# Moving y's normalisation from VectorE to ScalarE in a fixed-point selective-scan block

## The chip, the cores and the metric

The kernel runs on one core of a Trainium2 chip. The metric is the device time of one execution in microseconds (us). Five engines work side by side, each through a program of its own, and wait for each other on semaphores: TensorE (PE, with its weight loads shown apart as PEld), VectorE (DVE), ScalarE (ACT), GpSimd (POOL) and SyncE (SP), which here issues DMAs. Everything is fp32.

## The reference

Input is `x` of 2 batches x 1024 tokens x 128 channels. The block is a layer norm with modulation, an attention-like part, a residual, and then a mixture-of-experts part with 12 experts. The attention-like part is a selective scan whose inputs depend on its own output; it is solved by 8 damped steps and evaluated once more:

```
def fp_step(y_prev):
    x_tilde = (x - y_prev) @ W_mix.T + y_prev
    bc = _shift1(y_prev) @ W_bc.T
    Bt = bc_normalize(B0 + bc[..., :16]);  Ct = bc_normalize(C0 + bc[..., 16:])
    y = _selective_scan(x_tilde, delta, A, Bt, Ct, D)
    return layer_norm(y)          # ln_gamma * (y - mean) * rsqrt(var + EPS) + ln_beta
y_star = fori_loop(0, 8, lambda i, y: y + 0.99 * (fp_step(y) - y), 0)
y = fp_step(y_star)
z2 = z + _shift1(y) @ W_zy.T
return silu(z2) * y @ W_out.T
```

The scan has 256 channels x 16 states: `h = exp(dt * A) * h + (dt * u) * b`, then `y = sum over states of h * c, + D * u`.

## The kernel before

Time is cut into 4 chunks of 256 tokens. Within a chunk all 9 evaluations (`EV`) are done for both batches, 18 units of work, before the next chunk starts; the state at a chunk's end is kept for each evaluation. The 256 x 16 scans of a unit are 32 tiles of 128 partitions x 256 time steps. A *slot* is the time of one unit's 32 scans. The first slot and the last slot of a chunk are written out, the 16 between them are a loop of 8 turns with two slots each (batch 1, then batch 0). While batch b's unit is scanned, the *chain* of the other batch runs: its last output is reduced, normalised and turned into the inputs of its next unit. The order on every engine is written out by hand.

What each engine does in a slot:

- ScalarE (`slot`, `form`, `c_tiles`, `c_out`): 32 passes `v_times_b` that make `U` = v times B, in eight halves `h` of four passes; the copies of the reduced y out of PSUM (`yTs`); the square root `sd` of the variance; the damped old y (`gy`); for the next unit the Relu `ssf` and Sqrt `sdb` of the norms of B and C, then `Bn`, `cexp` and `crep`.
- TensorE (`slot`): for each of eight groups `g` of four tiles, `inputs(u, g)` transposes `U` into the PSUM ring `ups` (two halves of two tiles each), and `reduce(u, g)` sums POOL's products over the states into `yps`. `start_y` puts D * u there first. Steps of the chain are called at places `(g, part)`: part 0 between the halves of `inputs`, part 1 behind `inputs`, part 2 behind the reduction. `back_y` transposes y so that tokens lie on partitions, `forth_n` transposes the normalised y back, `mix_x` and `mix_y` form the next unit's mixed x and its B and C, `rep_c` transposes C for `crep`.
- VectorE (`scans`): 32 scans, one per tile. Steps of the chain are called after the scan of the tile whose number is their place: `stats` (bn-stats of y from PSUM), `aggregate`, `normalise`, `update` (damped new y), `bc_copy`, `bc_square`, `bc_sum` (sum, square and row sums for B and C), `inverse` (the reciprocal `rn`), `v_mixed` (v), `xd_in` (xD).
- POOL (`multiply`): the product of each group's four scans with C, and a copy of the last states.

The places before are these, the numbers for VectorE being tiles and those for TensorE `(g, part)`:

```
P_BACK, P_FORTH, P_MIX, P_REP = ((1, 2), (3, 1), (4, 1), (7, 0))
D_STATS, D_AGGR, D_NORM, D_UPDATE, D_COPY, D_SQUARE, D_SUM, D_INVERSE, D_INPUTS, D_DX = \
    (7, 8, 9, 12, 14, 14, 14, 18, 18, 22)
A_C, A_END, A_COPY, A_ROOT, A_NORM = (2, 4, 4, 5, 6)
```

VectorE's `normalise` waits for ScalarE's square root, takes the reciprocal, waits for it, and then makes the normalised y in two instructions of 128 x 256 from PSUM (one for each 128 tokens). ScalarE goes on with its halves of `U` meanwhile. At a chunk's end the last two units have no update; ScalarE's `y_final` writes y, and the next chunk's projections, its softplus (a polynomial on VectorE) and its decays (Exp on ScalarE) are made around the last and first slots. After the four chunks the experts' part follows; nothing of it is changed.

Of the kernel before, what the change touches and what calls it, by code (L numbers as in the profile page):

```python
# [19 lines left out]
ACT = mybir.ActivationFunctionType  # L20
# [3 lines left out]
DI, NS, RK = 256, 16, 8  # L24
T = 256
NC = L // T
NT = T // 128
# [3 lines left out]
EPS = 1e-5  # L31
# [14 lines left out]

P_BACK, P_FORTH, P_MIX, P_REP = ((1, 2), (3, 1), (4, 1), (7, 0))

D_STATS, D_AGGR, D_NORM, D_UPDATE, D_COPY, D_SQUARE, D_SUM, D_INVERSE, D_INPUTS, D_DX = \
    (7, 8, 9, 12, 14, 14, 14, 18, 18, 22)


A_C, A_END, A_COPY, A_ROOT, A_NORM = (2, 4, 4, 5, 6)
# [11 lines left out]
def adaln_block_kernel(nc, hidden, WinT, WxT, Wdt9, AlogS, WbcT, WzyT, WmixT, chanT, WoutT,  # L67
                       Ws1, bs1T, Ws2, bs2, We1, be1T, We2, be2, Wr, br, cT, wmod, consts, out):
    ctx = ExitStack()
    with ctx:  # L70
        def sb(name, shape, dt=F32):
            return ctx.enter_context(nc.sbuf_tensor(name, shape, dt))

        def ps(name, shape):
            return ctx.enter_context(nc.psum_tensor(name, shape, F32))

        def sem(name):
            return ctx.enter_context(nc.semaphore(name))
# [56 lines left out]
        mv = sb("mv", [128, NTT, 2])  # L135
        sd = sb("sd", [128, NTT])
        rs = sb("rs", [128, NTT])
        nrm = sb("nrm", [128, NT, DI])
        gy = sb("gy", [128, 2, T])
        xmid = sb("xmid", [128, NC, NTT, DM])  # L140
# [3 lines left out]
        mm = ps("mm", [128, 2, 512])  # L144
# [17 lines left out]
        quarter = sem("quarter"); quarter_d = sem("quarter_d"); quarter_p = sem("quarter_p")  # L162
        u_ok = sem("u_ok"); scanned = sem("scanned"); carried = sem("carried")
        g_ok = sem("g_ok"); summed = sem("summed"); y_ev = sem("y_ev"); y_t = sem("y_t")
        l_stat = sem("l_stat"); l_agg = sem("l_agg"); l_sd = sem("l_sd"); l_rs = sem("l_rs")
        l_n = sem("l_n"); n_T = sem("n_T"); gy_ok = sem("gy_ok"); y_head = sem("y_head"); y_new = sem("y_new")
        y_tail = sem("y_tail")

# [284 lines left out]
        def _(act):  # L453
            A = nc.scalar.activation
# [3 lines left out]
            def v_times_b(vu, b, h):  # L458

                q = h // 2  # L460
                if h == 0:
                    act.wait_ge(bn_ok, vu + 1)
                    act.wait_ge(v_ok, vu + 1)
                if h % 2 == 0:
                    act.wait_ge(u_ok, vu * 16 + 4 * q - 12)
                for n in (2 * (h % 2), 2 * (h % 2) + 1):
                    for tt in range(NT):
                        last = A(U[:, q, tt, :, 32 * n:32 * n + 32],  # L468
                                 v[:, b, tt, :].rearrange("p (k d) -> p k d", k=8),
                                 ACT.Copy, scale=Bn[:, b, tt, 4 * q + n:4 * q + n + 1])  # L470
                if h % 2:
                    last.then_inc(quarter, 1)
# [21 lines left out]
            def form(vu, b):  # L494

                c_tiles(vu, b)
                for h in range(A_C):
                    v_times_b(vu, b, h)
                c_out(vu, b)
                for h in range(A_C, A_END):  # L500
                    v_times_b(vu, b, h)

            def decays(c, n):
# [7 lines left out]
                             scale=Aneg[:, tile:tile + 1])  # L511
                last.then_inc(decay_ok, 1)

            def slot(u, b, i, nth=None, last=False, nxt=True, ahead=None):


                w, o = u - 1, 1 - b
                head(o, i)
                if not last:
                    old_y(o, nth)  # L520
                for blk in range(2):
                    act.wait_ge(summed, w * 8 + 7 + blk)
                    A(yTs[:, blk, :], yps[:, blk, 0:T], ACT.Copy).then_inc(y_ev, 1)  # L523
                    if blk == 0:
                        for h in range(A_END, A_COPY):
                            v_times_b(u, b, h)
                for h in range(A_COPY, A_ROOT):
                    v_times_b(u, b, h)
                act.wait_ge(l_agg, w * 2 + 2)
                A(sd[:, 0:NT], mv[:, 0:NT, 1], ACT.Sqrt, bias=EPS).then_inc(l_sd, 1)  # L530
                for h in range(A_ROOT, A_NORM):
                    v_times_b(u, b, h)
                if last:
                    y_final(w, o)
                for h in range(A_NORM, 8):
                    v_times_b(u, b, h)
                if nxt:
                    form(u + 1, o)
                if not last:
                    act.wait_ge(y_new, nth + 1)  # L540
                    alone(act)
                    tail(o, i)
                if ahead:
                    ahead()
# [6 lines left out]
            def head(b, i):  # L551

                A(yT[:, b, :, 0], kept(b, i), ACT.Copy).then_inc(y_head, 1)
# [5 lines left out]
            def old_y(b, nth):  # L559

                act.wait_ge(y_new, nth)
                for blk in range(2):
                    A(gy[:, blk, :], yT[:, b, blk, 1:T + 1], ACT.Identity, bias=damp[:, blk, 1:2],
                      scale=1.0 - STEP).then_inc(gy_ok, 1)
# [40 lines left out]
            def chunk(c, more):  # L605
                for n in range(8, 16):
                    decays(c, n)

                act.wait_ge(v_ok, c * UC + 1)
                act.wait_ge(bn_ok, c * UC + 1)  # L610
                for n in range(4):
                    for tt in range(NT):
                        last = A(U[:, 3, tt, :, 32 * n:32 * n + 32], v[:, 0, tt, :].rearrange("p (k d) -> p k d", k=8),
                                 ACT.Copy, scale=Bn[:, 0, tt, 12 + n:13 + n])
                last.then_inc(quarter, 4)

                form(c * UC + 1, 1)
                with act.Fori(0, EV - 1) as i:
                    u = c * UC + i * 2
                    n = c * (UC - 2) + i * 2 + 1  # L620
                    slot(u + 1, 1, i, n)
                    slot(u + 2, 0, i, n + 1)
                w = c * UC + UC - 2
                if more:
                    norm_in(c + 1)

                def ahead():

                    act.wait_ge(u_ok, (w + 1) * 16 + 8)
                    delta_in(c + 1)  # L630
                slot(w + 1, 1, EV - 1, last=True, nxt=False, ahead=ahead if more else None)
                head(1, EV - 1)
                for blk in range(2):
                    act.wait_ge(summed, (w + 1) * 8 + 7 + blk)
                    A(yTs[:, blk, :], yps[:, blk, 0:T], ACT.Copy).then_inc(y_ev, 1)
                if more:
                    xm_out(c + 1)
                act.wait_ge(l_agg, (w + 1) * 2 + 2)
                A(sd[:, 0:NT], mv[:, 0:NT, 1], ACT.Sqrt, bias=EPS).then_inc(l_sd, 1)
                y_final(w + 1, 1)  # L640
                if more:
                    c_tiles((c + 1) * UC, 0)
                for m in range(2):
                    act.wait_ge(z_mm, c * 2 + m + 1)
                    A(sT[:, m, :], yps[:, m, :], ACT.Silu).then_inc(z_silu, 1)
                if not more:
                    act.wait_ge(row_mm, 1)
                    A(rows[:, 0:2, :, :].rearrange("p k b d -> p (k b d)"), mm[:, 1, :], ACT.Copy).then_inc(row_sb, 1)
                    A(rows[:, 2, :, :].rearrange("p b d -> p (b d)"), mm[:, 0, 0:NB * DM], ACT.Copy).then_inc(row_sb, 1)
                if more:  # L650
                    c_out((c + 1) * UC, 0)
                    decay_start(c + 1)
# [19 lines left out]
            for c in range(NC):  # L672
                act.wait_ge(f_T, c + 1)
                for b in range(NB):
                    A(hTf[:, c, b * T:(b + 1) * T], ups[:, c, b * T:(b + 1) * T], ACT.Identity, bias=modT[:, 3, b:b + 1],
                      scale=modT[:, 4, b:b + 1]).then_inc(f_h, 1)
# [65 lines left out]
        def _(dve):  # L742
            V = nc.vector
# [82 lines left out]
            def normalise(w):  # L826
                dve.wait_ge(l_sd, w + 1)
                V.reciprocal(rs[:, 0:NT], sd[:, 0:NT]).then_inc(l_rs, 1)
                dve.wait_ge(l_rs, w + 1)
                for tt in range(NT):  # L830
                    V.tensor_scalar(nrm[:, tt, :], mm[:, 0, tt * DI:(tt + 1) * DI], mv[:, tt, 0:1], rs[:, tt:tt + 1],  # L831
                                    ALU.subtract, ALU.mult).then_inc(l_n, 1)

            def update(w, b):

# [387 lines left out]
        def _(pe):  # L1223
# [44 lines left out]
            def start_y(u, b, first=None):  # L1268

                if first is None:  # L1270
                    pe.wait_ge(y_ev, u * 2)
                else:
                    pe.wait_ge(x_mid, first + 1)
                pe.wait_ge(xd_ok, u + 1)
                for blk in range(2):
                    for tt in range(NT):
                        MM(yps[:, blk, 128 * tt:128 * tt + 128], xD[:, b, tt, 128 * blk:128 * blk + 128], ident[:, :],  # L1277
                           start=(tt == 0), stop=False, skip_group_check=True)

            def reduce(u, g):  # L1280

# [269 lines left out]
            def shared_down(c):  # L1551
# [22 lines left out]
               skip_group_check=True).then_inc(r_rank, 1)  # L1574
# [115 lines left out]
```

## Time and profile before

| | |
|---|---|
| median of 3 runs | 2265.81 us (2264.69 to 2268.49) |
| profiled execution | 2265.54 us, its span 2263.7 us |
| busy share of the span | VectorE 90%, GpSimd 70%, TensorE 75%, ScalarE 65% |
| mean granted TensorE clock | 0.966 of 2.4 GHz |
| from one slot of the loop to the next | 25.14 us |

The span goes from the first to the last instruction of the profiled execution. Engine busy times count instructions' durations; durations of neighbours overlap a little on VectorE and ScalarE, so distances from start to start say more than durations. The next section shows rows of one loop slot, of a chunk's first slot and of a chunk's last slot, all between 990 and 1145 us.

### The profile page before, as it was taken

Reading aid. Unit: us, or ns where it says so; the run is one execution under the profiler, and the core shown is the slowest. Engines: PE = TensorE matmul, PEld = TensorE weight load, DVE = VectorE, ACT = ScalarE, POOL = GpSimd, SP = SyncE. Lnnn points to the kernel's source line nnn. Section 1 sums busy time; section 2 is a strip of 40 time slices with the busy share of each in tenths; the row PEclk is TensorE's granted clock in tenths of the full one; section 3 lists DMA queues with packets and bytes.
Section 4 is the critical chain, followed back from the end, with each engine's and each line's share of the span. In section 5 each row is a group of like instructions: output and inputs, shape, how many; then the busy total and the mean of one; then the engine's idle time right before and its main releaser. Section 6 shows DMA issues by size and latency. Waiting matters only on the chain.

```text
span 2263.7 us, 47310 instructions
## 1 busy us (share of the span) xinstructions
PE 1695.0 (75%) x13913; PEld 1215.5 (54%) x13913; DVE 2039.0 (90%) x3917; ACT 1461.3 (65%) x3714; POOL 1594.5 (70%) x1293
## 2 busy tenths in 40 slices
PE   3777777776777777777777877787877787768764
PEld 2555555554555555555555555555555555545664
DVE  4899999998899999997999999998999999964455
ACT  3877677766767776766776677658677667731332
POOL 0787778775777877773788778866778877851663
PEclk7999999999999999998999999999999999987998
DMA  5000000000000000000000000000000000050112
GB/s 48 1 1 0 0 0 0 0 0 2 1 0 0 0 0 0 0 0 2 2 0 0 0 0 0 0 1 1 1 0 0 0 0 0 0 158 8 35 39 77
DMA packets 58462, 21.39 MB, mean 9 GB/s; under 512 B 38934, under 2 KB 54956, under 8 KB 58380
## 3 DMA queue, kind: packets, MB, share of 16 engines
q1 hardware_dynamic: 55628, 14.74, 3.0%
q0 software_dynamic: 2752, 5.64, 1.0%
q8 instruction: 40, 0.66, 0.1%
q14 instruction: 42, 0.34, 0.1%
HBM read 15.46 MB, written 4.92 MB: 9 GB/s over the span
## 4 chain that ended last, share of the span: by engine, by line
issue 32%; PE 23%; DVE 20%; POOL 16%; ACT 4%; SPq 2%; DVEq 2%; POOLq 1%; DMA 0%; ACTq 0%
POOL gring L381 15%; DVE hring L872 9%; PE ups L1305 7%; PE yps L1284 5%; DVE xD L804 2%; PE mm L1317 2%; PE mm L1628 2%; DVE U L923 2%; SPq L298 2%; ACT decay L510 2%; DVE xm L1200 2%; PE ups L1613 1%; POOL hcar L384 1%; PE yps L1277 1%; ACT yTs L523 1%
## 5 line engine op out<-in xcount | busy, mean ns | idle before, releaser
L381 POOL TENSOR_TENSOR gring<-hring,crep 128x1024 f32<-128x1024 f32 x576 | 1362.4, 2365 | 411.6 <-DVE hring L872 344.5
L872 DVE TENSOR_TENSOR_SCAN hring<-decay,hcar,ups 128x256 f32<-128x256 f32 x2304 | 1518.5, 724 | 27.2 <-PE ups L1305 18.8
L468 ACT ACTIVATE U<-v,Bn 128x256 f32<-128x256 f32 x2176 | 895.3, 496 | 0.0
L1305 PE MATMUL ups<-ident,U 128*128 128x128 f32 x4608 | 644.8, 281 | 7.5 <-issue 6.4
L1305 PEld LDWEIGHTS ups<-ident,U 128*128 128x128 f32 x4608 | 507.8, 142 | 209.8 <-issue 190.0
L1284 PE MATMUL yps<-gring,sel 128*32 128x256 f32 x4608 | 371.3, 392 | 318.5 <-POOL gring L381 318.5
L1284 PEld LDWEIGHTS yps<-gring,sel 128*32 128x32 f32 x4608 | 91.4, 108 | 462.0 <-POOL gring L381 402.2
L1248 PE MATMUL mm<-imix,yT 128*128 128x256 f32 x544 | 134.2, 389 | 0.0
L482 ACT ACTIVATE Bn<-bcs,rn 128x16 f32<-128x16 f32 x144 | 36.4, 300 | 148.8 <-DVE rn L795 148.8
L491 ACT ACTIVATE crep<-mm 128x512 f32<-128x512 f32 x144 | 78.2, 595 | 69.1 <-PE mm L1264 69.1
L523 ACT ACTIVATE yTs<-yps 128x256 f32<-128x256 f32 x136 | 51.1, 376 | 104.2 <-PE yps L1284 104.2
L194 POOL TENSOR_TENSOR U<-v,Bn 128x1024 f32<-128x1024 f32 x16 | 39.4, 2490 | 108.2 <-DVE v L800 108.2
L384 POOL COPY hcar<-hring 128x4 f32 (+1 forms) x576 | 110.1, 191 | 0.0
L1248 PEld LDWEIGHTS mm<-imix,yT 128*128 128x128 f32 x544 | 98.1, 190 | 10.5
L485 ACT ACTIVATE cexp<-bcs,rn 128x512 f32<-128x512 f32 x144 | 94.9, 706 | 0.0
L1264 PE MATMUL mm<-ident,cexp 128*128 128x128 f32 x576 | 75.7, 275 | 21.0 <-ACT cexp L485 21.0
L429 POOL DMA_INDIRECT y_rows<-U,nx x43 | 47.3, 1100 | 46.0 <-DVE U L1176 45.1
L1326 PE MATMUL mm<-ident,nrm 128*128 128x128 f32 x288 | 47.0, 286 | 43.3 <-DVE nrm L831 43.3
L477 ACT ACTIVATE ssf<-ss 128x4 f32<-128x4 f32 x72 | 14.8, 206 | 98.1 <-DVE ss L783 98.1
L1264 PEld LDWEIGHTS mm<-ident,cexp 128*128 128x128 f32 x576 | 65.7, 143 | 22.6 <-issue 18.2
L422 POOL DMA_INDIRECT U<-h_rows,nx x43 | 42.4, 986 | 50.0 <-DVE nx L1166 37.4
L1277 PE MATMUL yps<-ident,xD 128*128 128x128 f32 x576 | 77.5, 278 | 0.0
(230 smaller groups left out, 2010.0 us busy)
## 6 DMA issues: line engine op xcount, KB each, us to landing
decay<-in_We SPq DMA_DIRECT2D x12, 384.0 KB, 7.1
decay<-in_We SPq DMA_DIRECT2D x12, 192.0 KB, 7.1
gring<-y_rows SPq DMA_DIRECT2D x8, 256.0 KB, 4.9
xmid<-in_hidden SPq DMA_DIRECT2D x8, 128.0 KB, 3.1
h_rows<-U SPq DMA_DIRECT2D x4, 256.0 KB, 3.0
out<-xmid SPq DMA_DIRECT2D x8, 128.0 KB, 2.0
U<-h_rows,nx POOLq DMA_INDIRECT x43, 2.7
y_rows<-U,nx POOLq DMA_INDIRECT x43, 2.4
```

The source lines that it names most:

```text
L381: nc.gpsimd.tensor_tensor(gring[:, g % 4, :, :], hring[:, g % 4, :, :], crep[:, b, q:q + 1, :].to_broadcast([128, 4, T]), ALU.mult).then_i ...
L384: nc.gpsimd.tensor_copy(car, hring[:, g % 4, :, T - 1]).then_inc(carried, 1)
L468: last = A(U[:, q, tt, :, 32 * n:32 * n + 32], v[:, b, tt, :].rearrange("p (k d) -> p k d", k=8), ACT.Copy, scale=Bn[:, b, tt, 4 * q + n:4 ...
L485: A(cexp[:, tt, :, :], bcs[:, tt, 1, :].rearrange("p (n o) -> p n o", o=1).to_broadcast([128, NS, 32]), ACT.Copy, scale=rn[:, tt, 1:2]).th ...
L491: A(crep[:, b, 2 * k:2 * k + 2, :].rearrange("p q t -> p (q t)"), mm[:, k, :], ACT.Copy).then_inc(crep_ok, 1)
L523: A(yTs[:, blk, :], yps[:, blk, 0:T], ACT.Copy).then_inc(y_ev, 1)
L872: last = V.tensor_tensor_scan(hring[:, g % 4, j, :], decay[:, tile, b, :], ups[:, (2 * g + k) % 4, (j % 2) * T:(j % 2 + 1) * T], car(tile, ...
L1248: last = MM(mm[:, 0, tt * DI:(tt + 1) * DI], yT[:, b, k, 1 + 128 * tt:129 + 128 * tt], imix[:, k, :], start=False, stop=(k == 1), skip_gro ...
L1264: last = TR(mm[:, q // 2, (q % 2) * T + 128 * tt:(q % 2) * T + 128 * tt + 128], cexp[:, tt, 4 * q:4 * q + 4, :].rearrange("p n d -> p (n d ...
L1277: MM(yps[:, blk, 128 * tt:128 * tt + 128], xD[:, b, tt, 128 * blk:128 * blk + 128], ident[:, :], start=(tt == 0), stop=False, skip_group_c ...
L1284: last = MM(yps[32 * j:32 * j + 32, g % 2, 0:T], sel[:, :], gring[:, g % 4, j, :], start=False, stop=(g // 2 == 3), skip_group_check=True)
L1305: last = TR(ups[:, (2 * g + k) % 4, (j % 2) * T + 128 * tt:(j % 2) * T + 128 * tt + 128], U[:, q, tt, 4 * blk + j, :], ident[:, :])
```

## The change

`normalise` is taken from VectorE but for the reciprocal. ScalarE, behind its square root, makes the negative mean itself, waits for VectorE's reciprocal, multiplies the two to a bias (`nmr`, one column for each 128 tokens), and then makes the normalised y with two Identity passes `rs * y + nmr` from PSUM. The U halves 5 to 7 stand behind that. On TensorE `forth_n` moves behind the reduction of group 1. On VectorE `update` moves one tile later, the B and C steps two, the reciprocal and v one, xD one. The calls of `start_y` get the transpose flag; they multiplied by the identity before.

```diff
-P_BACK, P_FORTH, P_MIX, P_REP = ((1, 2), (3, 1), (4, 1), (7, 0))
+P_BACK, P_FORTH, P_MIX, P_REP = ((1, 2), (3, 2), (4, 1), (7, 0))
 D_STATS, D_AGGR, D_NORM, D_UPDATE, D_COPY, D_SQUARE, D_SUM, D_INVERSE, D_INPUTS, D_DX = \
-    (7, 8, 9, 12, 14, 14, 14, 18, 18, 22)
+    (7, 8, 9, 13, 16, 16, 16, 19, 19, 23)
...
+            def root(w):
+                act.wait_ge(l_agg, w * 2 + 2)
+                A(sd[:, 0:NT], mv[:, 0:NT, 1], ACT.Sqrt, bias=EPS).then_inc(l_sd, 1)
+                A(negm[:, :], mv[:, 0:NT, 0], ACT.Copy, scale=-1.0).then_inc(l_neg, 1)
+
+            def normalise(w):
+                act.wait_ge(l_neg, w + 1)
+                act.wait_ge(l_rs, w + 1)
+                for tt in range(NT):
+                    A(nmr[:, tt:tt + 1], negm[:, tt:tt + 1], ACT.Copy, scale=rs[:, tt:tt + 1]).then_inc(l_nmr, 1)
+                for tt in range(NT):
+                    act.wait_ge(l_nmr, w * NT + tt + 1)
+                    A(nrm[:, tt, :], mm[:, 0, tt * DI:(tt + 1) * DI], ACT.Identity, bias=nmr[:, tt:tt + 1],
+                      scale=rs[:, tt:tt + 1]).then_inc(l_n, 1)
...
                 for h in range(A_COPY, A_ROOT):
                     v_times_b(u, b, h)
-                act.wait_ge(l_agg, w * 2 + 2)
-                A(sd[:, 0:NT], mv[:, 0:NT, 1], ACT.Sqrt, bias=EPS).then_inc(l_sd, 1)
+                root(w)
+                normalise(w)
                 for h in range(A_ROOT, A_NORM):
                     v_times_b(u, b, h)
...
-                act.wait_ge(l_agg, (w + 1) * 2 + 2)
-                A(sd[:, 0:NT], mv[:, 0:NT, 1], ACT.Sqrt, bias=EPS).then_inc(l_sd, 1)
+                root(w + 1)
+                normalise(w + 1)
                 y_final(w + 1, 1)
...
             def normalise(w):
                 dve.wait_ge(l_sd, w + 1)
                 V.reciprocal(rs[:, 0:NT], sd[:, 0:NT]).then_inc(l_rs, 1)
-                dve.wait_ge(l_rs, w + 1)
-                for tt in range(NT):
-                    V.tensor_scalar(nrm[:, tt, :], mm[:, 0, tt * DI:(tt + 1) * DI], mv[:, tt, 0:1], rs[:, tt:tt + 1],
-                                    ALU.subtract, ALU.mult).then_inc(l_n, 1)
...
                         MM(yps[:, blk, 128 * tt:128 * tt + 128], xD[:, b, tt, 128 * blk:128 * blk + 128], ident[:, :],
-                           start=(tt == 0), stop=False, skip_group_check=True)
+                           start=(tt == 0), stop=False, is_transpose=True, skip_group_check=True)
```

## Rows read from the trace of the kernel before

**Rows 1.** Windows: busy us (instructions) per engine, granted clock, DMA share, GB/s.
```profile
1080.00:1560.00 480.00, 371.69 (x3149) 261.32 (x3150) 470.12 (x863) 335.93 (x851) 365.62 (x290) 0.98 0.00 0
```

**Rows 2.** Timeline, VectorE, one loop slot: start, length, line, tiles, count.
```profile
1118.14 0.13 DVE L828 RECIPROCAL rs<-sd 128x2 f32<-128x2 f32 x1
1118.31 0.99 DVE L831 TENSOR_SCALAR nrm<-mm,mv,rs 128x256 f32<-128x256 f32 x2
1119.22 2.01 DVE L872 TENSOR_TENSOR_SCAN hring<-decay,hcar,ups 128x256 f32<-128x256 f32 x3
1121.15 0.85 DVE L839 SCALAR_TENSOR_TENSOR yT<-mm,damp,gy 128x256 f32<-128x256 f32 x2
1121.92 1.37 DVE L872 TENSOR_TENSOR_SCAN hring<-decay,hcar,ups 128x256 f32<-128x256 f32 x2
1123.32 0.23 DVE L772 TENSOR_TENSOR bcs<-mm,xm 128x64 f32<-128x64 f32 x1
...
1126.55 0.15 DVE L795 RECIPROCAL rn<-sdb 128x4 f32<-128x4 f32 x1
1126.62 0.66 DVE L800 TENSOR_TENSOR v<-mm,delta 128x512 f32<-128x512 f32 x1
...
1143.28 0.14 DVE L828 RECIPROCAL rs<-sd 128x2 f32<-128x2 f32 x1
```

**Rows 3.** Timeline, ScalarE, the same slot.
```profile
1117.73 4.89 ACT L468 ACTIVATE U<-v,Bn 128x256 f32<-128x256 f32 x12
1124.10 0.20 ACT L477 ACTIVATE ssf<-ss 128x4 f32<-128x4 f32 x1 [1.48 <-DVE ss L783]
```

**Rows 4.** Groups by line and shape, whole execution: busy us, mean ns | idle before.
```profile
L381 POOL TENSOR_TENSOR gring<-hring,crep 128x1024 f32<-128x1024 f32 x576 | 1362.4, 2365 | 411.6 <-DVE hring L872 344.5 <-PE yps L1284 51.7
...
L482 ACT ACTIVATE Bn<-bcs,rn 128x16 f32<-128x16 f32 x144 | 36.4, 300 | 148.8 <-DVE rn L795 148.8
...
L570 ACT ACTIVATE yT<-mm,chan 128x256 f32<-128x256 f32 x16 | 8.2, 562 | 16.0 <-PE mm L1326 16.0
...
L1277 PE MATMUL yps<-ident,xD 128*128 128x128 f32 x576 | 77.5, 278 | 0.0
...
L1317 PE MATMUL mm<-ident,yTs 128*128 128x128 f32 x288 | 48.5, 292 | 36.5 <-ACT yTs L523 34.4 <-ACT yTs L635 2.1
```

**Rows 5.** Timeline, TensorE, the same loop slot.
```profile
1119.36 0.66 PE L1326 MATMUL mm<-ident,nrm 128*128 128x128 f32 x4 [0.58 <-DVE nrm L831]
1121.38 1.09 PE L1305 MATMUL ups<-ident,U 128*128 128x128 f32 x8
```

**Rows 6.** Timeline, first slot of a chunk, VectorE and ScalarE.
```profile
1066.02 4.74 ACT L510 ACTIVATE decay<-mm,Aneg 128x512 f32<-128x512 f32 x8 [1.36 <-PE mm L1388]
...
1072.79 0.23 DVE L772 TENSOR_TENSOR bcs<-mm,xm 128x64 f32<-128x64 f32 x1 [5.15 <-PE mm L1243]
...
1075.33 0.21 ACT L479 ACTIVATE sdb<-ssf 128x4 f32<-128x4 f32 x1
1076.02 0.15 DVE L795 RECIPROCAL rn<-sdb 128x4 f32<-128x4 f32 x1
```

**Rows 7.** Timeline, last slot of a chunk and behind it, VectorE and ScalarE.
```profile
1012.73 2.66 DVE L872 TENSOR_TENSOR_SCAN hring<-decay,hcar,ups 128x256 f32<-128x256 f32 x4 [1.28 <-PE ups L1305]
...
1019.34 2.62 DVE L919 TENSOR_SCALAR U<-U 128x1024 f32<-128x1024 f32 x1 [0.44 <-ACT U L590]
...
1031.08 0.20 ACT L479 ACTIVATE sdb<-ssf 128x4 f32<-128x4 f32 x1
1031.88 0.17 DVE L795 RECIPROCAL rn<-sdb 128x4 f32<-128x4 f32 x1
```

**Rows 8.** Timeline, TensorE, ahead of a chunk's last slot, at a lower clock.
```profile
993.42 1.11 PE L1349 MATMUL mm<-ident,nx 128*128 128x128 f32 x4 [3.08 <-DVE nx L899]
994.33 1.91 PE L1305 MATMUL ups<-ident,U 128*128 128x128 f32 x8
996.17 1.08 PE L1284 MATMUL yps<-gring,sel 128*32 128x256 f32 x8
```

More of the change, by code:

```diff
@@ L137, in adaln_block_kernel @@
         rs = sb("rs", [128, NTT])
+        negm = sb("negm", [128, NT])
+        nmr = sb("nmr", [128, NT])
         nrm = sb("nrm", [128, NT, DI])
@@ L164, in adaln_block_kernel @@
         g_ok = sem("g_ok"); summed = sem("summed"); y_ev = sem("y_ev"); y_t = sem("y_t")
-        l_stat = sem("l_stat"); l_agg = sem("l_agg"); l_sd = sem("l_sd"); l_rs = sem("l_rs")
+        l_stat = sem("l_stat"); l_agg = sem("l_agg"); l_sd = sem("l_sd"); l_neg = sem("l_neg"); l_nmr = sem("l_nmr"); l_rs = sem("l_rs")
         l_n = sem("l_n"); n_T = sem("n_T"); gy_ok = sem("gy_ok"); y_head = sem("y_head"); y_new = sem("y_new")
```

## The prediction

> **What bounds the kernel now.** I read the busy shares of the page first (the table above: VectorE 90%), then a window that is nearly all loop, then one loop slot engine by engine in the timeline, then the places where the loop is entered and left. In the window VectorE is busy 470.12 of 480 us, POOL 365.62 and ScalarE 335.93 [rows 1]. TensorE's busy time is inflated by pipelining, so I judge it by its waits.
>
> In the timeline of one slot the reader should add start-to-start distances on VectorE. The reciprocal of y's deviation starts at 1118.14 and again at 1143.28: 25.14 us per slot. Three scans take from 1119.22 to 1121.15, 0.643 us each [rows 2]. Nearly every row starts where its predecessor's time runs out. The one gap is before the B and C sum: two scans from 1121.92 give 1123.21, and the sum starts at 1123.32, so 0.11 us is a wait for TensorE [rows 2]. In the loop VectorE's own program sets the period, and what is taken off it is won until another engine's result comes late.
>
> **Part 1: two subtract-and-multiply instructions leave VectorE.** The reciprocal starts at 1118.14, the normalising pair at 1118.31, the next scan at 1119.22 [rows 2]. Without the pair the scan need not wait for the reciprocal's result either; the nearest row for "reciprocal, then an instruction that doesn't read it" is 1126.55 to 1126.62, 0.07 us [rows 2]. The scan then starts at 1118.21: 1.01 us won. If it starts only where the pair did, 0.91 us.
>
> **Part 2: ScalarE makes the normalised y.** After the square root it makes the negative mean (0.1 us of issue, while it would wait for the reciprocal anyway), then waits for the reciprocal, which ends at 1118.28. The first tiny product starts at 1118.31 and takes about 0.30, the mean of a short ScalarE instruction with a scale from a tile [rows 4]; then two Identity passes from PSUM with scale and bias from tiles. The same form as in L570: 0.562 us each and 1.02 us for two, so 0.46 apart [rows 4]. They start at 1118.62 and 1119.08 and end at 1119.64, against 1119.30 for VectorE's pair before (1118.31 + 0.99) [rows 2]. The next U tiles, which started at 1117.73, start at 1119.54: 1.81 us later [rows 3].
>
> Queued behind this on ScalarE: twelve U passes (4.8 us from start to next start), then the Relu for B and C, which idled 1.48 us until VectorE's sum and started at 1124.10 [rows 3]. Now 1119.54 + 4.8 = 1124.34 for it. VectorE's sum, by its new schedule below, ends at 1124.22. So ScalarE's own idle time takes the insert up, with 0.1 us beyond it, and the reciprocal that waits for this (rn) comes later still.
>
> Bounds for the insert: with every instruction's full duration in series after the reciprocal (0.30 x 2 + 0.562 x 2 + four hand-overs of 0.03) the U tiles start at 1120.12, 0.58 later than taken; with overlap as in the rows, 1119.54. I take the latter, since all neighbouring ScalarE rows overlap so [rows 3, 4].
>
> The two passes take 0.99 us on VectorE and 1.02 us on ScalarE [rows 2, 4]; only the first is time that sets the period. The Trainium skill, "ScalarE: Activation LUTs", Rules for kernel authors, says to put multiplies and adds on VectorE and not on ScalarE, which speaks against this move. Its timing section would give one pass 186 + 2 x 93 + 0.833 x 256 = 585 ns, an estimate, and with that the sum below stays as it is.
>
> **Part 3: the later places.** New VectorE schedule: scan at 1118.21, four scans, update at 1120.78 (one scan later in the program, but 0.37 earlier in time). TensorE's four transposes of the normalised y, at 1119.36 before [rows 5], start at 1119.70 and take 0.66, so their result is there at about 1120.4: 0.36 us of slack. Update takes 0.77, three scans follow, and the B and C sum is due at 1123.48. Its input: TensorE now reduces before the transposes, then the x product (about 1), then the U transposes of group 4, which need the four U passes after the normalisation: 1119.54 + 1.2 + 0.5 + 0.06 = 1121.30, against 1121.38 before [rows 5]. From that start to the sum on VectorE it took 1123.32 - 1121.38 = 1.94 us, so the input is there at 1123.24, 0.24 before it is due. The 0.11 wait of before goes. Then: three scans, reciprocal and v at 1126.06 (Sqrt done at 1124.8); scan of tile 20 at 1126.70, whose U transposes start at 1125.5 and take 0.66 per half, 0.5 of slack; xD after tile 23 at about 1129.3, ahead of TensorE's C transposes, which wait for it some 0.2 us with nobody behind them short. POOL needs eight times 2.365 us per slot [rows 4] and eight short copies, some 20.4, so it fits. No DMA is in the loop, and nothing is moved past SP's or POOL's queue. The way from the last scan over POOL back to bn-stats has no changed piece.
>
> So a slot goes from 25.14 to 25.14 - 1.01 - 0.11 = 24.02 us. The loop runs 4 chunks x 8 x 2 = 64 slots: **-71.7 us**.
>
> **Part 4: start of y as transposes.** The four calls of a slot are two records each (576 for 288 calls), a transpose is one (L1317, 288) [rows 4]; eight records of the U transposes take 1.09 us in the loop [rows 5], some 0.11 us for each further record, so TensorE saves about 0.45 us per slot. In the loop that is hidden behind VectorE: 0. It counts in a chunk's first slot.
>
> **The places outside the loop.** First slot of a chunk: VectorE idles 5.15 us before the B and C sum at 1072.79 [rows 6]. Two scans more are now ahead of that wait, inside the idle time (their inputs are made by transposes that stand ahead of this mix in TensorE's program). The wait itself ends earlier by the 0.45 us of part 4, since ScalarE's decays waited 1.36 us for TensorE, whose transposes for them come behind the start of y [rows 6]. The Sqrt comes behind a table load and ends at 1075.54; minus 0.45, the reciprocal starts at 1075.1 instead of 1076.02 [rows 6], 0.9 earlier, and one scan fewer follows it: 1.5 us, four times: **-6.0 us**. Bounds: 0.64 (only the one scan) to 1.54 each.
>
> Last slot of chunks 0 to 2: VectorE waits 1.28, then 0.44 us for the next chunk's inputs, made by TensorE and ScalarE [rows 7]; the 1.01 saved turns into waiting: 0. ScalarE's part of that path comes about 0.2 later. Afterwards the second normalising pair leaves VectorE too, 1.0 us, but the next reciprocal, at 1031.88, needs ScalarE's Sqrt, which ended at 1031.28 behind y's final pass [rows 7]. That pass follows the normalised y, here 0.35 later; so the reciprocal starts at about 1031.66, a gain of 0.22. Together **0**, bounds -1.0 to +0.5 each, three times. Last slot of chunk 3 has no such inputs: **-1.0**. The final normalisation there is followed by TensorE work that hides it: 0.
>
> Sum: 71.7 + 6.0 + 0 + 1.0 = 78.7. The profiled execution took 2265.54 us around a span of 2263.7, and the median of three runs is 2265.81. 2265.5 - 78.7 = **2187 us**.
>
> **Rival A: ScalarE comes late.** Same direction, smaller. If the U tiles start up to 0.58 later (the upper bound), group 4's transposes, the mix and the B and C sum move with them: 0.58 - 0.24 = 0.34 us of waiting per slot, 22 us in all: 2187 to 2209. For it: slack of only 0.24 and 0.36 on two hand-overs. Against: overlap in all rows of ScalarE. It can't turn the sign: that needs 1.12 + 0.24 = 1.36 us of lateness. 20%.
>
> **Rival B, the other side: TensorE's clock falls.** The loop already keeps TensorE waiting for POOL, and the change takes real matmuls away. At the lower level of 1.2 GHz eight transposes took 1.91 us and a reduction 1.08 [rows 8], against 1.09 for the transposes in the loop [rows 5]; 0.21 us for each further transpose. A slot has 84 transposes (17.9 us), eight reductions (8) and mixes of at most 7: some 33 us, longer than 25.14. The slot would then be TensorE's, 8 us slower than before: 2777 us if in every slot. It decides from about nine slots on (78.7 against 8 + 1.1 each). Against: the granted clock is 0.98 in a window where about half of the records are transposes [rows 1], and the low stretch began after TensorE had been idle for 3.08 us [rows 8], longer than any of its waits in a loop slot (the reduction waits for POOL up to 1.6). The Trainium skill, "TensorE: Matmul & The Clock Gate", Part 4, says that transposes don't count as busy for the clock in the way matmuls do, which makes this rival likelier; the trace speaks against its mattering here. 3%.
>
> **Rival C: the program's order doesn't free VectorE.** The 0.07 after the reciprocal is 0.17, and the 0.11 wait stays: 0.91 x 64 = 58 us, plus 6 at the edges, 2202. 7%.
>
> **Numbers.** Forecast as summed, 70%, with its own range 2181 to 2193 (edges from -3 to +5, slack used up by 0.05 per slot). With A and C the range is 2178 to 2207. About 0.2%, 4.5 us, is what this kernel's measurement can tell from no change. Faster 0.96 (forecast, A, C), same 0.01, slower 0.03 (B).
>
> **What would show it.** VectorE: bn-stats every 24.0 us, no normalising pair, no idle before the B and C sum. ScalarE: Relu at once after the U passes, with its idle gone. TensorE: L1277's records halved, clock 0.98. First slot: wait before the sum under 3.5 us. Wrong if idle time before update or before the sum appears on VectorE (A), or if transposes take 0.2 us apart in the loop (B).

## The result and the profile after

The changed kernel takes 2279.26 us (median of 5 runs, 2277.53 to 2281.58), against 2265.81 us before: the ratio is 1.006, with a 95% interval from 1.0045 to 1.0075. It is slower, where 2187 us was forecast. Its profiled execution has a span of 2277.4 us, against 2263.7.

The first lines of the page of the changed kernel (busy us, share of the span, instructions), and two of its groups by line and shape (busy us, mean ns | idle before):

```profile
PE 1724.6 (76%) x13625; PEld 1216.2 (53%) x13625; DVE 2057.8 (90%) x3773; ACT 1567.6 (69%) x4074; POOL 1593.2 (70%) x1293
```
```profile
L798 DVE TENSOR_TENSOR sq<-bcs 128x64 f32<-128x64 f32 x72 | 112.6, 1563 | 2.5
...
L530 ACT ACTIVATE nrm<-mm,nmr,rs 128x256 f32<-128x256 f32 x144 | 72.0, 549 | 0.0
```

VectorE has 144 instructions fewer and is still busy longer. The pair that left it was 144 passes of 128 x 256; the group that grew is one that the change didn't touch but for its place: the square for B and C, 128 x 64 with both inputs from `bcs`. Before, its 72 rows took 0.225 us each. Now they take 1.56 us on average: 64 of them 1.73 us, the eight others 0.22 to 0.23. 64 x 1.5 = 96 us.

The kernel before, in the slot of [rows 2], VectorE's square and POOL's multiplies on either side of it:

```profile
1120.76 2.38 POOL L381 TENSOR_TENSOR gring<-hring,crep 128x1024 f32<-128x1024 f32 x1 [1.96 <-DVE hring L872]
...
1123.58 0.22 DVE L779 TENSOR_TENSOR sq<-bcs 128x64 f32<-128x64 f32 x1
...
1124.80 2.36 POOL L381 TENSOR_TENSOR gring<-hring,crep 128x1024 f32<-128x1024 f32 x1 [1.53 <-DVE hring L872]
```

One loop slot of the changed kernel, VectorE and POOL (columns as in [rows 2], which it answers):

```profile
1127.13 0.13 DVE L847 RECIPROCAL rs<-sd 128x2 f32<-128x2 f32 x1
1127.18 2.64 DVE L887 TENSOR_TENSOR_SCAN hring<-decay,hcar,ups 128x256 f32<-128x256 f32 x4
...
1129.74 0.85 DVE L854 SCALAR_TENSOR_TENSOR yT<-mm,damp,gy 128x256 f32<-128x256 f32 x2
1130.51 2.01 DVE L887 TENSOR_TENSOR_SCAN hring<-decay,hcar,ups 128x256 f32<-128x256 f32 x3
...
1131.96 2.35 POOL L383 TENSOR_TENSOR gring<-hring,crep 128x1024 f32<-128x1024 f32 x1 [0.76 <-DVE hring L887]
...
1132.44 0.20 DVE L791 TENSOR_TENSOR bcs<-mm,xm 128x64 f32<-128x64 f32 x1
1132.67 1.73 DVE L798 TENSOR_TENSOR sq<-bcs 128x64 f32<-128x64 f32 x1
...
1134.26 0.19 POOL L386 COPY hcar<-hring 128x4 f32 x1
1134.43 0.22 DVE L802 TENSOR_REDUCE ss<-sq 128x4 f32<-128x64 f32 x1
```

The reader is to see three things. The scan follows the reciprocal by 0.05 us, and neither update nor the B and C sum has an idle time in brackets: these steps came as forecast. The square starts 0.71 us into POOL's multiply, which runs from 1131.96 to 1134.31, and ends at 1134.40, just behind it. And no idle time is shown: VectorE counts as busy while it is held, so neither the view of waits nor the idle column names it. Only the duration of a known instruction gives it away.

ScalarE and TensorE in the same slot, against [rows 3, 5]:

```profile
1127.36 0.48 ACT L527 ACTIVATE nmr<-negm,rs 128x1 f32<-128x1 f32 x2 [0.45 <-DVE rs L847]
...
1127.74 1.00 ACT L530 ACTIVATE nrm<-mm,nmr,rs 128x256 f32<-128x256 f32 x2
1128.64 4.89 ACT L470 ACTIVATE U<-v,Bn 128x256 f32<-128x256 f32 x12
...
1130.47 1.09 PE L1320 MATMUL ups<-ident,U 128*128 128x128 f32 x8 [0.15 <-ACT U L470]
1131.39 0.98 PE L1258 MATMUL mm<-wbc,yT 128*128 128x32 f32 x8
```

The normalising passes start 0.61 us after the reciprocal's start (0.48 forecast) and the U passes 1.51 (1.40 forecast). The 0.11 is inside the slack: the last row shown, which makes the B and C part of the mix, ends at 1132.37, and the sum starts at 1132.44 without a wait. From one slot to the next it is now 25.47 us, against 25.14; without the 1.50 that the square takes longer it would be 23.97, where 24.02 was forecast.

### The profile page after: what moved, and what is told of

It is laid out like the page before. It is cut to its first block, busy times and chain, and to the rows that moved or that the text cites. A ratio compares the mean times of both kernels' runs of the same rounds, so it can differ in the third digit from the quotient of the medians.

```text
span 2277.4 us, 47092 instructions
## 1 busy us (share of the span) xinstructions
PE 1724.6 (76%) x13625; PEld 1216.2 (53%) x13625; DVE 2057.8 (90%) x3773; ACT 1567.6 (69%) x4074; POOL 1593.2 (70%) x1293
## 4 chain that ended last, share of the span: by engine, by line
PE 34%; DVE 24%; issue 17%; ACT 13%; POOL 8%; DVEq 2%; SPq 2%; POOLq 0%; DMA 0%; ACTq 0%
DVE hring L887 14%; PE ups L1320 11%; POOL gring L383 7%; PE yps L1299 6%; PE mm L1263 5%; ACT U L470 4%; ACT nrm L530 3%; PE mm L1258 2%; PE mm L1332 2%; DVE xD L823 2%; PE mm L1643 2%; DVE xm L1215 2%; SPq L300 2%; ACT decay L512 2%; DVE U L938 1%
## 5 line engine op out<-in xcount | busy, mean ns | idle before, releaser
L1320 PE MATMUL ups<-ident,U 128*128 128x128 f32 x4608 | 662.2, 285 | 20.3 <-ACT U L470 9.1
L1320 PEld LDWEIGHTS ups<-ident,U 128*128 128x128 f32 x4608 | 522.3, 145 | 227.2 <-issue 197.3
L1299 PE MATMUL yps<-gring,sel 128*32 128x256 f32 x4608 | 379.0, 400 | 293.0 <-POOL gring L383 293.0
L1279 PE MATMUL mm<-ident,cexp 128*128 128x128 f32 x576 | 102.3, 337 | 26.5 <-ACT cexp L487 17.6
L798 DVE TENSOR_TENSOR sq<-bcs 128x64 f32<-128x64 f32 x72 | 112.6, 1563 | 2.5
L1279 PEld LDWEIGHTS mm<-ident,cexp 128*128 128x128 f32 x576 | 83.8, 174 | 40.5 <-issue 40.0
L519 ACT ACTIVATE sd<-mv 128x2 f32<-128x2 f32 x72 | 14.6, 203 | 93.7 <-DVE mv L843 93.7
L512 ACT ACTIVATE decay<-mm,Aneg 128x512 f32<-128x512 f32 x96 | 57.6, 719 | 27.7 <-PE mm L1403 27.7
```

The source lines that it names most:

```text
L512: last = A(decay[:, tile, :, :].rearrange("p b t -> p (b t)"), src, ACT.Exp, scale=Aneg[:, tile:tile + 1])
L798: V.tensor_tensor(sq[:, :, :, :], bcs[:, :, :, :], bcs[:, :, :, :], ALU.mult).then_inc(m_step, 1)
L1279: last = TR(mm[:, q // 2, (q % 2) * T + 128 * tt:(q % 2) * T + 128 * tt + 128], cexp[:, tt, 4 * q:4 * q + 4, :].rearrange("p n d -> p (n d ...
L1299: last = MM(yps[32 * j:32 * j + 32, g % 2, 0:T], sel[:, :], gring[:, g % 4, j, :], start=False, stop=(g // 2 == 3), skip_group_check=True)
L1320: last = TR(ups[:, (2 * g + k) % 4, (j % 2) * T + 128 * tt:(j % 2) * T + 128 * tt + 128], U[:, q, tt, 4 * blk + j, :], ident[:, :])
```

## The experiments

Two theories. **P (port):** a VectorE instruction with two inputs from SBUF can't run while a POOL multiply does, and is held until that ends. Before, the square (1123.58) fell between two multiplies (1120.76 to 1123.14, and from 1124.80); two tiles later it falls into one. **O:** the square is slow for a reason of its own place: ScalarE's new PSUM passes, TensorE's writes, or the chain's later steps.

The trace of the kernel before had a sign of P, in rows that the prediction didn't use: xD in a chunk's first slot, with both inputs from SBUF, takes 2.38 us, and in the loop, with one from PSUM, 0.67.

```profile
L804 DVE TENSOR_TENSOR xD<-mm,Dbc x68: 659/665/671, 84.4 to 1972.0; 128x512 f32<-128x512 f32 x68
L804 DVE TENSOR_TENSOR xD<-xm,Dbc x4: 2376/2376/2379, 58.3 to 1542.9; 128x512 f32<-128x512 f32 x4
```

(one source line: least, median and largest duration in ns, first and last start).

**1. POOL's multiply of group 3 waits for the square.**

```diff
                     pool.wait_ge(scanned, u * 16 + 2 * g + 2)
+                    if g == 3 and mixed:
+                        pool.wait_ge(m_step, u * 2 + 4)
```

(`mixed` is true in all slots but a chunk's last; `m_step` counts the sum and the square of B and C, two for each unit.)

> Theory P (port): VectorE's square for B and C, whose two inputs both lie in SBUF, is held until POOL's running multiply has ended; the square is short and the loop period is what the prediction said, if POOL's multiply of group 3 starts behind the square. Then the square takes 0.23 us in all 72 rows, a slot 24.0 to 24.1 us, and the kernel 2185 to 2195 us. Theory O (the square is slow for another reason: ScalarE's new passes, TensorE's writes, the instruction's own place): its row stays at 1.7 us, a slot at 25.5 us, and the kernel at 2279 us or above, as POOL starts later too.

Measured: 2183.74 us (5 runs), ratio to the kernel before 0.9642 (0.9629 to 0.9655). Slot 23.96 to 23.98 us. All squares take 0.22 to 0.23 us, and POOL starts right behind:

```profile
1107.03 0.23 DVE L800 TENSOR_TENSOR sq<-bcs 128x64 f32<-128x64 f32 x1
1107.28 0.22 DVE L804 TENSOR_REDUCE ss<-sq 128x4 f32<-128x64 f32 x1
1107.33 2.37 POOL L385 TENSOR_TENSOR gring<-hring,crep 128x1024 f32<-128x1024 f32 x1 [1.76 <-DVE sq L800]
```

P holds, O falls: the square is in the same place with the same ScalarE and TensorE work around it. POOL idles 1.76 us there instead of 0.76, and VectorE doesn't come to wait for it. This version beats both kernels, and its time lies in the range that was forecast (2181 to 2193).

**2. The square with one factor from PSUM.** POOL isn't made to wait. The factor from PSUM leaves out the part of x, so this kernel is run for its time alone. (The rearrangements of the operands are left out below; 68 of the 72 squares take this form, all but the first of each chunk.)

```diff
-                V.tensor_tensor(sq[...], bcs[...], bcs[...], ALU.mult)
+                V.tensor_tensor(sq[...], mm[:, 1, 0:NT * 2 * NS], bcs[...], ALU.mult)
```

> In the loop the square takes one factor from PSUM instead of SBUF (it leaves out the x part in that factor, for its time only); POOL's multiply runs beside it as in the changed kernel. Theory P: an instruction with one SBUF input is not held: 0.23 us while POOL is busy, a slot 24.0 us. If any VectorE instruction in that place is held (theory O): 1.7 us and 25.5 us.

Measured: 2185.35 us (one run), slot 23.97 us. The group by line and shape:

```profile
L798 DVE TENSOR_TENSOR sq<-mm,bcs 128x64 f32<-128x64 f32 x68 | 15.3, 225 | 2.3
```

The same operation in the same place (0.71 us into the same multiply) takes 0.225 us once only one input lies in SBUF; its output lies in SBUF as before. So the second SBUF input makes the hold, not the place and not the engine's load.

**3. The later places alone**, in the kernel before (normalisation on VectorE, start of y as matmuls).

```diff
-P_BACK, P_FORTH, P_MIX, P_REP = ((1, 2), (3, 1), (4, 1), (7, 0))
+P_BACK, P_FORTH, P_MIX, P_REP = ((1, 2), (3, 2), (4, 1), (7, 0))
...
-    (7, 8, 9, 12, 14, 14, 14, 18, 18, 22)
+    (7, 8, 9, 13, 16, 16, 16, 19, 19, 23)
```

> The kernel before with the later places alone; normalisation stays on VectorE. Theory P: the square comes behind the scan of tile 15 that starts POOL's multiply of group 3, and is held for about 1.45 us: slot 26.5 us, kernel about 2265 + 64 x 1.4 = 2355 us. If ScalarE's new passes were the cause (theory O): square 0.23 us, slot 25.0 to 25.1 us, kernel 2255 to 2265 us.

Measured: 2347.82 us, ratio 1.037 (1.0354 to 1.0386); slot 26.51 us.

```profile
1138.71 2.35 POOL L381 TENSOR_TENSOR gring<-hring,crep 128x1024 f32<-128x1024 f32 x1 [0.76 <-DVE hring L872]
1139.18 0.20 DVE L772 TENSOR_TENSOR bcs<-mm,xm 128x64 f32<-128x64 f32 x1
1139.41 1.73 DVE L779 TENSOR_TENSOR sq<-bcs 128x64 f32<-128x64 f32 x1
```

The loss comes with the places alone, without anything on ScalarE.

**4. The same places, with POOL's group 3 behind the square.** Edits 1 and 3 in the kernel before.

> The kernel before with the later places and with POOL's group 3 behind the square; normalisation on VectorE. Theory P: what the held square cost in the run with the places alone goes, and only the 0.11 us wait is won: slot 25.0 us, kernel 2252 to 2260 us; the move to ScalarE is then worth the difference to the first experiment, 1.0 us per slot. If the move of the normalisation were worth less and the places more: slot under 24.8 us.

Measured: 2254.7 us, ratio 0.9961 (0.9948 to 0.9974); slot 25.01 us. Against experiment 1 (23.97) the move of the normalisation is worth 1.04 us per slot (1.01 forecast), and the places, free of the hold, 0.13 (0.11 forecast).

**5. The square one scan later still**, POOL as in the changed kernel.

```diff
-    (7, 8, 9, 13, 16, 16, 16, 19, 19, 23)
+    (7, 8, 9, 13, 17, 17, 17, 19, 19, 23)
```

> The changed kernel with the three B and C steps one scan later still (behind tile 17), no wait on POOL. Theory P: POOL's multiply starts at the same time after tile 15 and the square 0.64 us later into it, so it is held 0.64 us less: its row 1.1 us instead of 1.73, slot 24.85 us, kernel 2238 us. If the length were the instruction's own (theory O): 1.73 us and 25.47 us.

Measured: 2243.14 us, ratio 0.9903 (0.9886 to 0.9921); slot 24.9 us.

```profile
1113.81 2.36 POOL L383 TENSOR_TENSOR gring<-hring,crep 128x1024 f32<-128x1024 f32 x1 [0.75 <-DVE hring L887]
1114.93 0.19 DVE L791 TENSOR_TENSOR bcs<-mm,xm 128x64 f32<-128x64 f32 x1
1115.15 1.10 DVE L798 TENSOR_TENSOR sq<-bcs 128x64 f32<-128x64 f32 x1
```

The square starts 1.34 us into the multiply instead of 0.71 and takes 1.10 instead of 1.73: 0.63 later, 0.63 shorter. Its end follows the multiply's (1116.25 against 1116.17); its length isn't its own. A later place, of all things, made the changed kernel faster than the one before.

**6. The changed kernel with the places of before.**

> The changed kernel with all places of before: update behind tile 12, B and C steps behind tile 14. Theory P: the square falls before tile 15 is scanned, POOL is idle, 0.23 us; but VectorE waits about 0.3 us before update and about 1.0 us before the B and C sum, since their inputs come no earlier: slot 25.0 to 25.3 us, kernel 2255 to 2275 us. Theory O: square 1.7 us and slot 26.5 us.

Measured: 2292.11 us, ratio 1.0119 (1.0103 to 1.0134); slot 25.6 us, more than expected.

```profile
1109.37 2.00 DVE L887 TENSOR_TENSOR_SCAN hring<-decay,hcar,ups 128x256 f32<-128x256 f32 x3
1111.67 0.88 DVE L854 SCALAR_TENSOR_TENSOR yT<-mm,damp,gy 128x256 f32<-128x256 f32 x2 [0.31 <-PE mm L1341]
1112.46 1.38 DVE L887 TENSOR_TENSOR_SCAN hring<-decay,hcar,ups 128x256 f32<-128x256 f32 x2
1114.94 0.23 DVE L791 TENSOR_TENSOR bcs<-mm,xm 128x64 f32<-128x64 f32 x1 [1.10 <-PE mm L1258]
1115.20 0.23 DVE L798 TENSOR_TENSOR sq<-bcs 128x64 f32<-128x64 f32 x1
1115.68 0.22 DVE L802 TENSOR_REDUCE ss<-sq 128x4 f32<-128x64 f32 x1 [0.26 <-DVE sq L798]
```

The square is short (POOL is idle, waiting for tile 15), and the two waits are there, 0.31 and 1.10. From start to start they cost more, as the overlap with the scan ahead is lost too: three scans from 1109.37 give 1111.30, and update starts 0.37 later; two from 1112.46 give 1113.75, and the sum starts 1.19 later. 23.97 + 0.37 + 1.19 = 25.53 of the 25.6. The gap of 0.26 between the square and the row sum, in the rows shown, is in 3 of the 72 rows and not in the others; what makes it is open, and it doesn't set the slot. So the normalisation on ScalarE does need later places; the question was only which.

**7. The start of y as matmuls again**, with edit 1.

```diff
-                           start=(tt == 0), stop=False, is_transpose=True, skip_group_check=True)
+                           start=(tt == 0), stop=False, skip_group_check=True)
```

> The first experiment's kernel (POOL's group 3 behind the square) with the start of y as matmuls again. By the prediction's part 4: nothing in the loop (slot 23.97 us), 0.45 us in each chunk's first slot, so 2 us more than with transposes, 2186 us. If TensorE's time mattered in the loop: 0.45 x 64 = 29 us more, 2213 us.

Measured: 2185.01 us, ratio 0.9645 (0.9628 to 0.9662), slot 23.96 to 23.98 us. Against experiment 1 that is 1.3 us, inside both intervals: nothing in the loop, as forecast; the 2 us at the edges can't be told from the medians. The traces tell more. From the start of xD in a chunk's first slot to the B and C sum it is 19.65 us in the first chunk and 20.40 in the last here, 19.20 and 19.94 in experiment 1 (19.68 and 20.40 in the kernel before): the transposes are worth 0.45 us there, as forecast. In the second and third chunk this stretch takes 27.3 to 29.8 us in the three kernels and hides it.

**8. The square on ScalarE**, row sum behind tile 18, reciprocal and v behind 20, xD behind 24.

```diff
-    (7, 8, 9, 13, 16, 16, 16, 19, 19, 23)
+    (7, 8, 9, 13, 16, 16, 18, 20, 20, 24)
...
+                act.wait_ge(m_step, vu * 2 + 1)
+                A(sq[:, :, :, :], bcs[:, :, :, :], ACT.Square).then_inc(m_step, 1)
                 act.wait_ge(bc_ok, vu + 1)
...
             def bc_square(vu):
-                dve.wait_ge(m_step, vu * 2 + 1)
-                V.tensor_tensor(sq[:, :, :, :], bcs[:, :, :, :], bcs[:, :, :, :], ALU.mult).then_inc(m_step, 1)
+                pass
```

> The changed kernel with the square as a ScalarE pass ahead of the Relu, the row sum two scans later, reciprocal and v one, xD one; POOL waits for nothing new. Theory P: VectorE then has no instruction with two SBUF inputs in the loop and nothing is held; 0.25 us of VectorE's time goes with the square: slot 23.7 us, kernel 2165 to 2172 us. Rival: ScalarE's pass comes behind its U passes and the later steps come too late for the next unit: idle on VectorE at the row sum or at tile 0, slot 24.0 to 24.6 us, kernel 2185 to 2225 us.

Measured: 2232.29 us, ratio 0.9862 (0.9844 to 0.9879), slot 24.57 us. The rival came, with its slot (24.0 to 24.6), but in another place than it named, and the kernel is 7 us above its upper bound of 2225: the slots make 64 x 0.60 = 38 of the 48.6 us over experiment 1, and the rest is open.

```profile
1107.72 0.20 DVE L793 TENSOR_TENSOR bcs<-mm,xm 128x64 f32<-128x64 f32 x1
1107.85 1.38 DVE L888 TENSOR_TENSOR_SCAN hring<-decay,hcar,ups 128x256 f32<-128x256 f32 x2
1109.14 0.20 DVE L803 TENSOR_REDUCE ss<-sq 128x4 f32<-128x64 f32 x1
1109.25 0.74 DVE L888 TENSOR_TENSOR_SCAN hring<-decay,hcar,ups 128x256 f32<-128x256 f32 x1
1109.98 1.09 PE L1321 MATMUL ups<-ident,U 128*128 128x128 f32 x8
...
1110.87 0.75 DVE L888 TENSOR_TENSOR_SCAN hring<-decay,hcar,ups 128x256 f32<-128x256 f32 x1 [0.88 <-PE ups L1321]
```

Nothing is held, but VectorE now reaches tile 20 with only three scans and one short step behind the B and C sum (in experiment 1 the square, the reciprocal and v lie there too), and the transposes of group 5 stand behind the mix and a reduction on TensorE. The slack of 0.5 us that the prediction gave tile 20 is gone, and 0.88 us of waiting takes its place. So TensorE's order around the mix is likely the next bound; no run here changes it.

## Why the prediction was wrong

**The step that failed** is in part 3: "POOL needs eight times 2.365 us per slot [rows 4] and eight short copies, some 20.4, so it fits", and with it the square counted at its old 0.26 us in the new place. POOL's time was compared as a sum; where in the slot it runs, and what VectorE does beside it, was not. The later B and C places lie behind the scan of tile 15, which starts POOL's multiply of group 3, and the square has two SBUF inputs. It costs 1.50 us per slot, 96 us, against the 81 that the rest wins. The Trainium skill, "SBUF — State Buffer", section "SBUF: two separate sides", says that VectorE and GpSimd share one pair of ports as an exclusive lock, that a VectorE instruction with two SBUF inputs needs it against a GpSimd instruction that reads SBUF, and that whichever starts first has it for its whole instruction while the other fully blocks. Experiments 1, 2 and 5 agree: held with two (1.73 us), not with one (0.225 us), and up to the multiply's end.

**Part 1 was right, and part 2 nearly.** The next scan starts 0.05 to 0.06 us after the reciprocal (0.07), and the move is worth 1.04 us per slot (1.01). ScalarE's passes take 1.00 us for two (1.02). What follows them is 0.11 later than said: the first tiny product starts 0.23 behind the reciprocal's start instead of 0.17, and the first pass 0.38 behind that instead of 0.31, as a hand-over comes behind the 0.30 that the product takes.

**Part 3's other steps** give no wait before update or the sum, and the old 0.11 is gone. But the slack of 0.24 before the sum came out near 0.04: the U transposes of group 4 start 3.34 us behind the reciprocal instead of 3.16, and the sum starts 0.07 behind the end of its input (1132.37 and 1132.44), where it started 0.03 behind it when VectorE was waiting (1123.29 and 1123.32 in the kernel before). That step held by little. With the hold out of the way the slot is 23.97 us (24.02), the loop 64 x 1.18 = 75.5 us shorter (71.7).

**Part 4 was right** in the loop (0), and its 0.45 us in a chunk's first slot stands in experiment 7. There the wait before the sum fell from 5.15 to 2.31 us:

```profile
1034.65 0.23 DVE L793 TENSOR_TENSOR bcs<-mm,xm 128x64 f32<-128x64 f32 x1 [2.31 <-PE mm L1260]
1037.43 0.18 DVE L816 RECIPROCAL rn<-sdb 128x4 f32<-128x4 f32 x1
```

(experiment 1, VectorE; it answers [rows 6]). This wait doesn't show part 4: it is 2.31 us in experiments 4 and 7 too, which have matmuls there, so the later places shortened it. From xD to the next reciprocal of y's deviation the first slot went from 39.64 to 38.10 us in the first chunk and from 40.35 to 38.84 in the last: 1.5 won, as forecast. **The edges.** In the last slot the normalised y comes through ScalarE, and the reciprocal of [rows 7] now waits for the Sqrt (0.86 us), as said. In experiment 1 it starts 4.01 us behind the reciprocal of y's deviation instead of 4.12, 0.11 won of the 0.22 forecast:

```profile
994.20 0.18 DVE L816 RECIPROCAL rn<-sdb 128x4 f32<-128x4 f32 x1 [0.86 <-ACT sdb L483]
```

From the last loop slot's reciprocal to the first one of the next loop it was 121.13 and 113.08 us at the second and third chunk's end, and is 118.67 and 110.54 in experiment 1: 2.5 won, where 1.1 (a loop slot's share) + 1.5 (the first slot) were forecast. At the first chunk's end it went from 118.90 to 119.70. The loss lies between xD and the sum, where VectorE waits for TensorE and ScalarE: 27.31 us before, at a mean granted clock of 0.88, and 29.37 at 0.82. How much of it the clock makes is open. Over the whole span experiment 1 is 81.9 us shorter, where 78.7 were forecast.

**The rivals.** A (ScalarE late) didn't come as a wait: 0.11 later, within the slack. C didn't come. B: the clock did fall a little, from a mean of 0.966 to 0.944. Windows of the changed kernel's loop (busy us and instructions per engine, granted clock, DMA share, GB/s):

```profile
1110.00:1120.00 10.00, 7.76 (x59) 5.14 (x57) 10.00 (x18) 7.89 (x19) 7.35 (x6) 0.83 0.01 2
1120.00:1130.00 10.00, 7.71 (x72) 5.15 (x72) 10.00 (x21) 7.47 (x24) 8.92 (x9) 1.00 0.00 1
```

These are short stretches at the lower of the two levels, and they cost nothing: all slots of the loop take 25.45 to 25.49 us on VectorE. Nor did the transposes bring them: experiment 1 has the new ones and a clock of 0.964, experiment 7 has matmuls in their place and 0.965, experiment 3 has matmuls too and 0.934. That goes against what made the prediction call this rival likelier, the statement of the Trainium skill, "TensorE: Matmul & The Clock Gate", Part 4, that transposes don't count as busy in the way matmuls do. The low stretches in the loop show in the changed kernel and in experiment 3, the two in which the square takes 1.73 us, and fewer in experiment 8 (0.954), in which nothing is held; what brings them isn't shown. And the low stretch of [rows 8] didn't wait for the end of TensorE's idle 3.08 us: the granted clock is 1.00 in 990.35 to 991.60 and 0.50 in 991.70 to 993.40, both in that idle time. None of the rivals was the one that decided.

## What to carry to other kernels

When a VectorE step is moved, look up what POOL is doing at the new place, and count the step's SBUF inputs. With two of them it costs its time plus what is left of POOL's running multiply, and POOL's multiplies here are ten times as long as the step. Compare durations of one shape in different places of the trace before trusting one, and make POOL wait for the short step, or give the step a PSUM input, rather than let the short step wait for POOL.

## What the runs showed of the hardware that was not expected

A short VectorE instruction (0.225 us) with two SBUF inputs ends 0.08 to 0.09 us after the POOL multiply that it started beside, whether that has 1.6 us or 1.0 us left to run. The time is booked as busy. The scans, with `decay` from SBUF and `ups` from PSUM, run beside every POOL multiply at 0.64 us each, and POOL's multiplies keep their 2.36 us.

The hold goes both ways, by who starts first. The kernel before shows it ahead of a chunk's first slot, where both engines multiply with two SBUF inputs (here the second chunk's):

```profile
544.09 2.92 DVE L194 TENSOR_TENSOR U<-v,Bn 128x1024 f32<-128x1024 f32 x1
545.88 2.87 POOL L194 TENSOR_TENSOR U<-v,Bn 128x1024 f32<-128x1024 f32 x1
546.92 2.38 DVE L804 TENSOR_TENSOR xD<-xm,Dbc 128x512 f32<-128x512 f32 x1
548.71 2.34 POOL L194 TENSOR_TENSOR U<-v,Bn 128x1024 f32<-128x1024 f32 x1
551.01 1.89 POOL L194 TENSOR_TENSOR U<-v,Bn 128x1024 f32<-128x1024 f32 x1
```

Rows two to four each start while the row ahead of them runs, and the rows end one after the other: 547.00, then 1.75 us later 548.75, then 0.55 later 549.30, then 1.75 later 551.05. The last POOL row has no such VectorE instruction beside it and takes 1.89. So a POOL multiply that starts beside a VectorE instruction with two SBUF inputs is held as well, and is booked as busy too (2.87 and 2.34 us instead of 1.89).
